# Five late reciprocal roots by Newton steps on VectorE instead of powers on GpSimd, with new instruction sequences on all engines

**Trace summary.** How to read it: one execution, slowest core, us unless ns; L and a number is a source line. 1 busy time by engine, 2 the same in 40 slices (tenths; PEclk the granted TensorE clock), 3 DMA queues, 4 the chain that set the end, 5 groups by cost and what they waited for, 6 DMA issues and landing times. The chain is left out here.

```text
span 797.7 us, 13769 instructions
## 1 busy us (share of the span) xinstructions
PE 658.3 (83%) x3713; PEld 509.8 (64%) x3713; DVE 560.9 (70%) x1643; ACT 515.4 (65%) x1223; POOL 464.3 (58%) x366
## 2 busy tenths in 40 slices
PE   3778798699879999999999999999967736588773
PEld 2447466467657776877787788768955625466652
DVE  3848949986897998899899978989864262033331
ACT  3896886985698899799969986797523311123220
POOL 2013023327155468866885886688787677467765
PEclk9889999887789999999999999999998687599997
DMA  4020001112013374566446443746665677688863
GB/s 145 21 60 1 1 27 34 48 49 79 7 60 117 92 212 88 114 160 167 113 107 181 110 104 83 207 125 145 135 143 129 159 187 147 169 185 185 195 140 29
DMA packets 81371, 88.91 MB, mean 111 GB/s; under 512 B 7360, under 2 KB 67792, under 8 KB 81296
## 3 DMA queue, kind: packets, MB, share of 16 engines
q1 hardware_dynamic: 54624, 61.42, 27.3%
q0 software_dynamic: 26672, 26.62, 18.6%
HBM read 54.55 MB, written 33.46 MB: 110 GB/s over the span
## 5 line engine op out<-in xcount | busy, mean ns | idle before, releaser
L653 POOL DMA_INDIRECT out<-xs x100 | 162.1, 1621 | 66.7 <-issue 31.7
L623 POOL DMA_INDIRECT rows<-payload,pos x128 | 132.1, 1032 | 81.1 <-DVE pos L1922 42.1
L1730 DVE SCALAR_TENSOR_TENSOR xbc<-T,table,xbc 128x511 f32<-128x511 f32 (+2 forms) x192 | 142.3, 746 | 11.6 <-ACT xbc L978 7.0
L1981 DVE SCALAR_TENSOR_TENSOR hid<-FV,wt,sg 128x256 f32<-128x256 f32 x142 | 61.9, 477 | 67.3 <-ACT sg L1027 43.9
L1034 ACT ACTIVATE xt<-FX 128x256 f32<-128x256 f32 x71 | 27.2, 382 | 110.8 <-PE FX L2614 105.1
L2467 PE MATMUL T<-h,win 128*128 128x512 f32 x128 | 76.3, 687 | 18.0 <-DVE xbc L1730 14.8
L1027 ACT ACTIVATE sg<-FG,wt 128x256 f32<-128x256 f32 x142 | 59.5, 473 | 44.5 <-PE FG L2624 44.3
L2624 PE MATMUL FG<-xt,wt 128*128 128x256 f32 x284 | 80.6, 409 | 7.3 <-ACT sg L1027 2.8
L2637 PE MATMUL FX<-wt,hid 128*128 128x128 f32 x568 | 79.4, 285 | 1.7 <-DVE hid L1981 1.7
L2624 PE MATMUL FV<-xt,wt 128*128 128x256 f32 x284 | 79.3, 404 | 1.2 <-DVE hid L1981 1.1
L1009 ACT ACTIVATE mda<-table,da 128x128 f32<-128x128 f32 x256 | 78.1, 402 | 2.6 <-DVE da L1723 2.6
(11 more groups left out here) (223 smaller groups left out, 1413.2 us busy)
## 6 DMA issues: line engine op xcount, KB each, us to landing
wt<-in_wt SPq DMA_DIRECT2D x71, 386.0 KB, 3.8
xs<-rows SPq DMA_DIRECT2D x50, 258.0 KB, 3.9
x<-in_x SPq DMA_DIRECT2D x8, 512.0 KB, 4.3
out<-x SPq DMA_DIRECT2D x8, 512.0 KB, 3.3
rows<-pad SPq DMA_DIRECT2D x8, 258.0 KB, 4.5
rows<-payload,pos POOLq DMA_INDIRECT x128, 2.8
mda<-rows SPq DMA_DIRECT2D x7, 258.0 KB, 3.7
decay<-rows SPq DMA_DIRECT2D x7, 258.0 KB, 3.9
```

The source lines that it names most:

```text
L623: pool.indirect_dma_start(d["rows"], bass.IndirectOffsetOnAxis(ap=pos[:, k, n:n + 1], axis=0), payload[:, n, :], None).then_inc(scattered, 16)
L653: pool.indirect_dma_start(d["out"], bass.IndirectOffsetOnAxis(ap=rows_of(t)[:, c, PAY - 1:PAY].bitcast(U32), axis=0), rows_of(t)[:, c, 0:D ...
L1730: last = nc.vector.scalar_tensor_tensor(out=xbc[:, t, k, tap:L], in0=T[:, k, 0:L - tap], scalar=w, in1=xbc[:, t, k, tap:L], op0=ALU.mult, ...
L1981: last = nc.vector.scalar_tensor_tensor(out=hid[:, t % 2, f, :], in0=FV[:, f * TR:(f + 1) * TR], scalar=wt[:, t % WR, B12 + FT + f:B12 + F ...
```

**Starting point.**

- time, median of 3 runs: 793.94 us (793.0 to 796.35)
- the profiled execution: its time, its span: 799.52 us, 797.7 us
- TensorE matmuls busy: 658.3 us (83%)
- VectorE busy: 560.9 us (70%)
- ScalarE busy: 515.4 us (65%)
- GpSimd busy: 464.3 us (58%)
- powers for norms 1 and 2 (line 564): 16, mean 1,760 ns, 28.2 us
- powers for y (line 564): 8, mean 1,922 ns, 15.4 us
- scatter transfers (line 623): 128, mean 1,032 ns, 132.1 us
- output adds (line 653): 142 in all; those from `xs` x100, mean 1,621 ns, 162.1 us
- TensorE busy, 0 to 240 us: 185.78 us, granted clock 0.89
- TensorE busy, 240 to 560 us: 309.60 us, granted clock 1.00
- TensorE busy, 560 to 680 us: 82.42 us, granted clock 0.82
- TensorE busy, 680 to 798 us: 80.47 us, granted clock 0.88

**Computes.**

```python
mod = (silu(c) @ wmod).reshape(16, 6, 1, -1)          # sa, ca, ga, sb, cb, gb
h = layernorm(x) * (1 + ca) + sa                      # norm 1
x = x + ga * mamba2(h)                                # ends in: y * silu(z); y * rsqrt(mean(y*y) + EPS) * norm_w; @ W_out
h = layernorm(x) * (1 + cb) + sb                      # norm 2
x = x + gb * moe(h)                                   # top 2 of 8 experts: silu(h W1 + b1) * (h W2 + b2), W3, + b3

def _layernorm(x, axis=-1, eps=1e-05):
    m = jnp.mean(x, axis=axis, keepdims=True)
    v = jnp.var(x, axis=axis, keepdims=True)
    return (x - m) / jnp.sqrt(v + eps)
```

**Change tried.** Five calls move from GpSimd's sequence to VectorE's: the roots of norm 1 of pair 7, of y of pairs 6 and 7, and of norm 2 of pairs 6 and 7. VectorE makes a root by a first guess from the bits of the number and three Newton steps, ten operations of 128 by 8 values, nearly all waiting for the one ahead. The functions were there before, without a caller. All sequences, those of the transfer issues too, are also reordered; every other call stays, with the same arguments. The late part of the diff, and two places further ahead:

```diff
@@ gpsimd
             load_win()
             power_norm1(0)
-            clear_buffers()
             power_norm1(1)
...
             weight_by_dt(2, 1)
-            scatter(0, 6)
+            clear_buffers()
...
-            power_norm1(7)
             weight_by_dt(5, 2)
...
-            power_y(6)
...
-            power_norm2(6)
...
             scatter(6, 3)
-            power_y(7)
             add_out(35)
             second_weight(6)
             scatter(6, 4)
             add_out(36)
-            power_norm2(7)
             scatter(6, 5)
+            scatter(6, 6)
             add_out(37)
-            scatter(6, 6)
             scatter(6, 7)
             add_out(38)
+            scatter(7, 0)
             add_out(39)
-            scatter(7, 0)
+            scatter(7, 1)
             add_out(40)
-            scatter(7, 1)
+            scatter(7, 2)
             add_out(41)
-            scatter(7, 2)
             scatter(7, 3)
             add_out(42)
             second_weight(7)
@@ vector
             y_chunk(5, 0)
...
+            moments1(7)
...
             next_state(5, 1)
-            moments1(7)
+            root_norm1(7)
+            conv_taps(6, 0)
             expert_out(15)
-            conv_taps(6, 0)
+            shift_norm1(7)
...
             expert_out(28)
             mean_square(6)
+            conv_taps(7, 7)
+            root_y(6)
             new_tiles(5)
             residual(6)
             moments2(6)
             expert_hidden(29)
+            root_norm2(6)
...
             new_tiles(6)
+            expert_out(35)
             mean_square(7)
-            expert_out(35)
             expert_hidden(36)
+            root_y(7)
             residual(7)
+            expert_hidden(37)
             expert_out(36)
-            expert_hidden(37)
             moments2(7)
+            root_norm2(7)
+            expert_hidden(38)
             expert_out(37)
-            expert_hidden(38)
+            shift_norm2(7)
             expert_out(38)
-            shift_norm2(7)
```

More of the change, by code:

```diff
@@ L398, in _ @@
             reload_x(4)
+            load_weights(0)
+            store_dump()
+            load_weights(1)
             load_gates(3)
+            load_rows(0)
             store_x1(2)
-            load_rows(0)
-            load_weights(0)
+            load_rows(1)
+            load_rows(2)
+            load_rows(3)
             reload_x(5)
[L404 to L408, removed]
             load_rows(4)
+            load_rows(5)
             load_weights(2)
-            load_rows(5)
             load_weights(3)
@@ L432, in _ @@
             load_weights(12)
+            load_weights(13)
+            load_gates(5)
+            load_weights(14)
+            load_weights(15)
             load_rows(14)
-            load_weights(13)
-            load_weights(14)
             load_rows(15)
-            load_weights(15)
+            load_rows(16)
             store_x1(4)
-            load_rows(16)
+            load_rows(17)
+            reload_x(7)
+            load_rows(18)
             load_weights(16)
-            reload_x(7)
@@ L469, in _ @@
+            load_rows(31)
+            store_x1(5)
+            load_gates(7)
             load_weights(28)
-            load_rows(30)
             load_weights(29)
+            load_rows(32)
             load_weights(30)
-            load_rows(31)
             load_weights(31)
+            store_x1(6)
             load_weights(32)
-            load_rows(32)
+            load_rows(33)
+            load_rows(34)
             load_weights(33)
-            load_rows(33)
-            store_x1(6)
-            load_rows(34)
@@ L689, in _ @@
             power_y(1)
+            scatter(0, 5)
+            scatter(0, 6)
             power_norm2(1)
@@ L692, in _ @@
             weight_by_decay(2, 0)
-            scatter(0, 5)
             weight_by_dt(2, 1)
-            scatter(0, 6)
+            clear_buffers()
             weight_by_decay(2, 1)
+            weight_by_dt(2, 2)
             scatter(0, 7)
             power_norm1(4)
-            weight_by_dt(2, 2)
             weight_by_decay(2, 2)
@@ L710, in _ @@
             scatter(1, 6)
+            scatter(1, 7)
             power_norm2(2)
@@ L714, in _ @@
             weight_by_dt(3, 1)
+            weight_by_dt(3, 2)
             weight_by_decay(3, 1)
-            scatter(1, 7)
+            weight_by_decay(3, 2)
             power_norm1(5)
-            weight_by_dt(3, 2)
-            weight_by_decay(3, 2)
             add_out(0)
             scatter(2, 0)
+            scatter(2, 1)
+            scatter(2, 2)
             weight_by_dt(3, 3)
-            scatter(2, 1)
+            scatter(2, 3)
             add_out(1)
-            scatter(2, 2)
-            scatter(2, 3)
-            add_out(2)
             second_weight(2)
             scatter(2, 4)
+            scatter(2, 5)
+            add_out(2)
+            scatter(2, 6)
             add_out(3)
             power_y(3)
-            scatter(2, 5)
             add_out(4)
-            scatter(2, 6)
             power_norm2(3)
+            add_out(5)
             weight_by_dt(4, 0)
             weight_by_decay(4, 0)
-            add_out(5)
+            scatter(2, 7)
             weight_by_dt(4, 1)
             weight_by_decay(4, 1)
-            scatter(2, 7)
-            add_out(6)
-            power_norm1(6)
             weight_by_dt(4, 2)
             weight_by_decay(4, 2)
+            power_norm1(6)
+            add_out(6)
             add_out(7)
+            scatter(3, 0)
             add_out(8)
-            scatter(3, 0)
+            scatter(3, 1)
             weight_by_dt(4, 3)
-            scatter(3, 1)
             add_out(9)
@@ L756, in _ @@
             scatter(3, 4)
+            scatter(3, 5)
+            power_y(4)
             add_out(11)
-            power_y(4)
-            scatter(3, 5)
-            add_out(12)
             scatter(3, 6)
+            scatter(3, 7)
             power_norm2(4)
@@ L764, in _ @@
             weight_by_decay(5, 0)
-            add_out(13)
+            add_out(12)
             weight_by_dt(5, 1)
             weight_by_decay(5, 1)
-            scatter(3, 7)
+            add_out(13)
             add_out(14)
-            power_norm1(7)
             weight_by_dt(5, 2)
@@ L775, in _ @@
             scatter(4, 0)
+            scatter(4, 1)
+            scatter(4, 2)
             weight_by_dt(5, 3)
-            scatter(4, 1)
+            scatter(4, 3)
             add_out(17)
-            scatter(4, 2)
-            scatter(4, 3)
-            add_out(18)
             second_weight(4)
             scatter(4, 4)
+            add_out(18)
             add_out(19)
             power_y(5)
+            add_out(20)
             scatter(4, 5)
-            add_out(20)
-            scatter(4, 6)
             power_norm2(5)
@@ L794, in _ @@
             weight_by_decay(6, 1)
+            scatter(4, 6)
             scatter(4, 7)
+            weight_by_dt(6, 2)
             add_out(22)
-            weight_by_dt(6, 2)
             weight_by_decay(6, 2)
             add_out(23)
+            weight_by_dt(6, 3)
             add_out(24)
             scatter(5, 0)
-            weight_by_dt(6, 3)
             scatter(5, 1)
+            scatter(5, 2)
             add_out(25)
-            scatter(5, 2)
             scatter(5, 3)
+            second_weight(5)
             add_out(26)
-            second_weight(5)
             scatter(5, 4)
+            scatter(5, 5)
+            scatter(5, 6)
             add_out(27)
-            scatter(5, 5)
-            power_y(6)
-            scatter(5, 6)
             scatter(5, 7)
+            add_out(28)
             weight_by_dt(7, 0)
-            add_out(28)
-            power_norm2(6)
             weight_by_decay(7, 0)
@@ L1197, in _ @@
             conv_first(3, 2)
+            conv_first(3, 3)
+            softplus_exp(3)
+            second_tanh(1)
+            normalise1(4)
+            take_yt(2, 0)
             weight_by_d(2, 3)
[L1199 removed]
+            squares(2, 1)
+            conv_first(3, 4)
             conv_silu(3, 0)
[L1201 to L1207 removed]
             conv_silu(3, 1)
             conv_first(3, 5)
+            z_silu(3, 0)
             take_yt(2, 1)
+            squares(2, 2)
+            take_yt(2, 2)
             masked_da(3, 0)
             masked_da(3, 1)
+            conv_silu(3, 2)
             conv_first(3, 6)
[L1214 removed]
             conv_first(3, 7)
[L1216 removed]
+            squares(2, 3)
             z_silu(3, 1)
[L1218 removed]
+            masked_da(3, 2)
             take_yt(2, 3)
             z_silu(3, 2)
[L1221 removed]
             z_silu(3, 3)
@@ L1306, in _ @@
             expert_input(8)
+            expert_silu(7)
             take_tokens(4, 2)
+            weight_by_d(4, 0)
+            weight_by_d(4, 1)
             take_tokens(4, 3)
-            expert_silu(7)
             modulate2(3)
+            squares(4, 0)
             conv_first(5, 0)
+            softplus_exp(5)
```

(181 more changed lines are left out.)

975 lines of the change are left out of this document (472 added, 503 removed).

**Predicted.** One chain was taken to bind: last pair's residual, root, second norm, logits, ranks, scatter, then row loads. About 8 us off 793.9, with order at zero plus or minus 6, gave 786 us, range 774 to 798; faster 0.66.

**After the run.** The kernel now needs 1.5% more time.

The changed kernel takes 807.97 us (median of four runs, 800.52 to 810.65) against 795.14 us for the kernel before (four runs, 793.0 to 798.04): ratio 1.015, 95% interval 1.011 to 1.019. It is slower by 1.5%, clear of the noise though less than 2%, and outside the range that was forecast. The profiled execution took 808.77 us with a span of 806.7 us; that of the kernel before was one of its slower ones (799.52 us), so the two traces stand 9 us apart where the medians stand 12.8 us apart.

A forecast was written before the change was run, and what follows sets the result against it.

The forecast's parts named there:

- The rest, the order alone: All engines' reordered sequences, apart from the gain of about 8 us: priced at zero, plus or minus 6 us.
- The strongest way to the other side: Nearly always busy TensorE, 240 to 560 us: a dozen new 1.3 us stalls, ending at 802 us; slower given 0.18.
- A Newton root takes about 2 us: VectorE, last pair: ten dependent small operations replace late GpSimd powers, saving 4.4 us at residual and 4.4 at shift, 8.8 us.
- GpSimd follows: GpSimd loses two late powers (4.3 us), a 4.59 us idle stretch; a 3.8 us add moves; scatter end credited 8 us.
- the gain passes to TensorE: TensorE idles 10.59 us until the last pair's first rows land at 682.9, so the earlier scatter's gain reaches it.
- The root for norm 1 is off the path: Moving pair 7's norm 1 root to VectorE was claimed to change nothing.
- The tail behind keeps its pace: The 115 us behind the last pair's first landed rows keep their pace, bound by the same tiles.

**Why the prediction was wrong.**

The forecast was 786 us, about 8 us faster; the change made the kernel 1.5% slower, 807.97 against 795.14 us.

**The main cause.** The new sequences put GpSimd's two products (x times dt, x times decay; 128x512, 1.04 us when undisturbed) on top of VectorE operations. The two engines then hold each other up: 23 VectorE lines were stretched by over 0.4 us, 24.1 us in all, against 10 and 8.2 us before, and the products grew from 62.5 to 70.9 us. VectorE, 196 us busy of 220, and TensorE, 213 of 220, had no room for it: the last pair's mean square came at 604.7 us instead of 586.0. What shows it: with the products replaced by memsets of about the same length, which read nothing, the new sequences took 789.71 us (0.992 of the kernel before) and the old ones 793.19 us (0.998). The memsets kept GpSimd busy about as long, no call or wait was moved, and the new sequences went from 1.015 to 0.992, while the old ones gained 0.2%, inside their noise.

**Step by step.**

- *The rest, the order alone, was priced at zero, plus or minus 6 us.* This step failed. With the five roots put back on GpSimd, the new sequences took 811.4 us, 2.1% over the kernel before, and with the memsets they took 789.71 us: what the order cost was the collisions that it places. The price could not be read from one trace of the old order; but that trace did have the warning, 10 stretched VectorE operations with a GpSimd product beside each, such as a 128x32 copy that took 1.36 us and 0.19 us at its shortest.
- *The strongest way to the other side was a dozen new stalls of TensorE between 240 and 560 us, ending at 802 us.* The place was right: in that stretch TensorE was busy 298.7 us instead of 309.6, and stood 13 times for 0.5 us or more (16.4 us) instead of 8 times (6.6 us), mostly for VectorE. The reason was missed. VectorE was late mostly because it was held up by GpSimd: with the memsets the new sequences had 8.7 us of such stands. The size was too small.
- *A Newton root takes about 2 us, and gives 4.4 us at the residual and 4.4 us at the shift.* It takes 2.0 us. The two waits shrank by 5.4 us (8.46 to 3.10) and 3.3 us (6.69 to 3.44), 8.6 us together against 8.8. The sum was right, the halves were 1 us too small and 1.1 us too large.
- *GpSimd follows, and the end of the last scatter gains 8 us by it.* The size was right, the sources only in part. Of some 12 us the forecast took 4.3 from the two powers that leave GpSimd, and the rest from an idle stretch and an output add that moves behind the first scatters; it then counted 8 without a working, so that the size fits is in part luck. From the last pair's mean square to its last scatter the changed kernel took 81.3 us against 90.6, 9.2 us less. But with the roots moved alone it took 89.3 us, 1.3 us less, and with the order changed alone 84.1 us, 6.5 us less: most of the gain came with the order, little with the roots. In the kernel before, the positions that the last pair's rows are scattered to are ready at 623.2 us, and the first scatter that uses them starts at 630.5, behind an output add: the roots' latency had 7 us of slack there until that add was moved. In the changed kernel the roots' gain also meets the landing of the previous pair's scatter, which the forecast had named: VectorE waits for it for 3.4 us before it writes the positions.
- *When the last scatter has landed the rows are loaded, so the gain passes to TensorE.* Only in part. Eight transfers of filler rows, one behind each expert's last token, must have landed too, and the new sequence issues them at 675.8 us instead of 656.1. The first tile came 10.2 us behind the start of the last scatter instead of 6.3.
- *The root for norm 1 is off the path: nothing.* Not borne out where it was traced. In the old order its 2.0 us stand on VectorE ahead of the logits. With the roots moved alone and 1.3 us of collisions beside it, TensorE stood for 2.87 us, its clock was at 0.50 for some 10 us, and that pair took 80.0 us instead of 74.0. That execution was the slowest of ten, so this is what can happen and not what each one pays; the ten together took 1.0026 of the kernel before, interval 0.9994 to 1.0058, no gain and no clear loss.
- *The tail behind keeps its pace.* Nearly: 110.5 us from the first tile of the last pair to the end, against 114.8.

Without collisions the sign of the forecast would have held, at less than half its size: 789.71 against 793.19 us, 3.5 us. In those two runs the last scatter starts at 669.83 against 675.61 us. How much of this is the roots' is not known, as the order gives most of what is gained behind the last mean square.

**What stays open.** How the 18.7 us divide between the stretched operations themselves, the waits that they start on other engines, some 3 us of order alone, and the clock (0.61 between 484 and 488 us in the changed kernel, behind a stand of 0.47 us) was not separated; nor was it tried which moved call makes which collision. Nor were the transfers of filler rows put back alone. A GpSimd start in a trace is rough, so which of the two engines came first cannot be read for each pair.

**What to carry to other kernels.**

When VectorE and GpSimd both work on SBUF tensors, an operation's length is not its own: compare each group's mean with its shortest member, and look on the other engine's timeline at the long ones, before any instruction is moved on either. Look first where both engines are set free by the same event: here a GpSimd product right behind a power met the VectorE operation that had waited for that power, five times, 0.85 us each. A reordering of a kernel whose busiest engines have little idle time (here 3% and 11% of the long middle stretch) is a change of its own with its own price, to be measured apart from the edit that it comes with. And a latency that is cut on one engine is worth only what the next engine in the chain was waiting for: compare when the result is ready (here the scatter positions, 623.2 us) with when it is first used (630.5 us).

**What the runs showed of the hardware.**

- A VectorE operation of 0.29 us took 2.41 us beside a GpSimd tensor_tensor of 128x512 and the issue of an indirect transfer ahead of it. With only GpSimd's indirect transfers beside them, 889 VectorE operations of the changed kernel stayed within 0.33 us of their shortest.
- Memsets of 128x512 in place of the products, for as long a time, left no VectorE line of the new sequences stretched by over 0.4 us.
- One-input operations are hit too: four of the changed kernel's 23 are tensor_scalar, one of them 2.09 us long instead of 0.16.
- Which operations are hit is a matter of tenths of a microsecond: with the roots moved alone, a product that started 4 us earlier hit two small operations that it had missed before, and with the order changed alone the costliest collisions moved from an operation of 0.29 us (`hot`) to one of 1.2 us (`decay`).
- TensorE's granted clock fell from 1.00 to 0.50 (1.2 GHz of 2.4 GHz) during a stand of 2.87 us, ahead of which it had been busy 10.00 us of 10, and was back at 1.00 some 10 us later. That pair took 6.0 us longer, about twice the stand.
